# Nine pairs of chunk 1 moved into the arrival of W, and ternary w_fc loaded by groups in the first feed-forward chunk

**Profile.** How to read it: one execution, slowest core, us unless ns; L and a number is a source line. 1 busy time by engine, 2 the same in 40 slices (tenths; PEclk the granted TensorE clock), 3 DMA queues, 4 the chain that set the end, 5 groups by cost and what they waited for, 6 DMA issues and landing times.

```text
span 3193.9 us, 47258 instructions; the slowest of 8 cores (3151.8 to 3193.9 us)
## 1 busy us (share of the span) xinstructions
PE 3065.2 (96%) x18205; PEld 1811.2 (57%) x18308; DVE 1410.5 (44%) x2022; ACT 1241.3 (39%) x1874; POOL 222.6 (7%) x342
## 2 busy tenths in 40 slices
PE   3799999999999699999999999999999999999997
PEld 2599888998998344444444444444444444444443
DVE  2354446666665210100577675000454454454454
ACT  3455565555553356666544444433111111111111
POOL 0000000000001000000000000000000000000000
PEclk9899999999999789999999999999999999999999
DMA  9888877878877955655678785334433333333231
GB/s 274 281 257 236 247 241 219 252 208 243 250 225 206 241 168 171 193 171 178 184 222 237 218 246 171 100 131 142 155 121 119 104 114 119 103 121 119 96 124 70
DMA packets 301487, 580.95 MB, mean 182 GB/s; under 512 B 148688, under 2 KB 194896, under 8 KB 283984
## 3 DMA queue, kind: packets, MB, share of 16 engines
q1 hardware_dynamic: 271280, 435.30, 46.4%
q0 software_dynamic: 29984, 142.62, 12.6%
HBM read 406.41 MB, written 137.89 MB: 170 GB/s over the span
## 4 chain that ended last, share of the span: by engine, by line
PE 87%; DMA 6%; SPq 2%; DVE 2%; issue 1%; ACT 1%; POOL 0%; DVEq 0%; ACTq 0%; POOLq 0%
PE psA L107 70%; PE psB L107 15%; DMA slab<-wfc 2%; SPq L103 2%; PE psB L139 1%; DMA xr<-W 1%; DVE st L95 1%; DMA xn1T<-xn 1%; DMA slab<-W 1%; ACT xn L87 1%; DMA xr<-x 0%; DMA x_s<-xr 0%; DMA xnT<-xn 0%; DMA xin<-x 0%; ACT vt L87 0%
## 5 line engine op out<-in xcount | busy, mean ns | idle before, releaser
L107 PE MATMUL psA<-xn1T,wq 128*128 128x512 bf16 x5017 | 1124.1, 385 | 27.2 <-DMA xn1T<-xn 21.5
L107 PE MATMUL psA<-xnT,wt 128*128 128x256 bf16 x8192 | 928.6, 276 | 71.8 <-DMA xnT<-xn 32.2
L107 PEld LDWEIGHTS psA<-xnT,wt 128*128 128x128 bf16 x8192 | 808.4, 99 | 177.0 <-issue 77.3
L107 PEld LDWEIGHTS psA<-xn1T,wq 128*128 128x128 fp8e4 x5120 | 506.6, 99 | 643.0 <-issue 98.0
L87 ACT ACTIVATE rbuf<-psA,am_fc 128x512 f32<-128x512 f32 x320 | 219.7, 686 | 553.3 <-PE psA L107 550.1
L107 PE MATMUL psA<-w,hs 128*128 128x512 fp8e4 x1600 | 349.9, 379 | 0.0
L107 PE MATMUL psB<-w,hs 128*128 128x512 fp8e4 x1600 | 349.9, 379 | 0.0
L135 DVE TENSOR_TENSOR_SCAN hTr<-gt,hTr,vt 128x256 f32<-128x256 f32 x224 | 167.8, 749 | 274.9 <-ACT vt L87 272.7
L95 DVE BATCH_NORM_STATS2 st<-xin 128x6 f32<-128x512 f32 x252 | 154.8, 677 | 279.5 <-DMA xin<-x_s 272.1
L107 PEld LDWEIGHTS psA<-w,hs 128*128 128x128 bf16 x1600 | 156.6, 98 | 188.8
L107 PEld LDWEIGHTS psB<-w,hs 128*128 128x128 bf16 x1600 | 156.6, 98 | 188.8
(11 more groups left out here) (55 smaller groups left out, 1752.2 us busy)
## 6 DMA issues: line engine op xcount, KB each, us to landing
slab<-wfc SPq DMA_DIRECT2D x160, 512.0 KB, 6.6
slab<-wpj SPq DMA_DIRECT2D x160, 512.0 KB, 5.1
h_s<-hst POOLq DMA_DIRECT2D x80, 512.0 KB, 4.0
pc<-h_s SPq DMA_DIRECT2D x64, 640.0 KB, 5.1
xr<-x POOLq DMA_DIRECT2D x32, 1024.0 KB, 7.1
x_s<-xr POOLq DMA_DIRECT2D x32, 1024.0 KB, 7.2
xin<-x_s SPq DMA_DIRECT2D x32, 1024.0 KB, 6.3
xb<-x_s SPq DMA_DIRECT2D x64, 512.0 KB, 4.3
```

Of the source, the lines that this page charges most:

```text
L107: return lambda e: e.matmul(*a, **k)
```

**Old kernel.**

| what | value |
|---|---|
| time, median of 3 runs | 3170.88 us (3165.0 to 3171.24) |
| profiled execution, its own time | 3195.55 us |
| profiled execution, span of the slowest core (core 0) | 3193.9 us |
| spans of the cores | 3151.8 to 3193.9 us |
| PE busy | 3065.2 us, 96% of the span |
| DVE busy | 1410.5 us, 44% |
| ACT busy | 1241.3 us, 39% |
| chain that ended last: PE, DMA | 87%, 6% of the span |

**Computes.**

```python
x = L0_attn_x                                    # (16, 2048, 2048)
# first block: gates and values, a scan along the sequence
params = einsum('btc,dc->btd', layernorm(x), W) + b      # W (4096, 2048)
gates, values = sigmoid(params[..., :2048]), tanh(params[..., 2048:])
h[t] = gates[t] * h[t-1] + values[t]
x = x + layernorm(h)
# second block: ternary weights, w_fc (5120, 2048), w_proj (2048, 5120)
a = max(mean(|w|), 1e-5); q = 1 if w > 0.7*a, -1 if w < -0.7*a, else 0; w_t = q * a
f = square(relu(einsum('bsd,hd->bsh', layernorm(x), w_t_fc)))
x = x + layernorm(einsum('bsh,dh->bsd', f, w_t_proj))
```

**Patch.** Chunk 0's loop also computes pair j - 7 of chunk 1 in each of its pairs 7 to 15, so that nine pairs of chunk 1 are done in it; a shorter loop does the other seven. The 25 h tiles this needs are the ring of 22 and three in the place of the ternary staging tiles, which are idle then; one more pair of gate and value tiles and a second buffer for x lie over the slabs. Steps of `rows`, `ln2` and `PREP` are dealt out anew: `PREP` begins in chunk 2 and takes 16 steps a chunk, instead of 14, in its first pass. Two of the ten groups of ternary w_fc are loaded in the last chunk of stage A, at pairs 11 and 13, and the other eight in the first chunk of stage F, at h tiles 1, 5, ..., 29; group g is first read at h tile 4g.

```diff
@@ -191,6 +191,16 @@
         y = [sb(cp, f"y{i}", [P, C], F32) for i in range(2)]
         hs1 = sb(cp, "hs1", [P, HH, P], BF16)
         cp.close()
+
+
+        cw = contextlib.ExitStack()
+        sb(cw, "gap0", [P, 12 * 1024], FP8)
+        xr2 = sb(cw, "xr2", [P, C], F32)
+        gt2 = sb(cw, "gt2", [P, CHA], F32)
+        vt2 = sb(cw, "vt2", [P, CHA], F32)
+        sb(cw, "gap1", [P, 10 * 1024], FP8)
+        hTx = sb(cw, "hTx", [P, 3, CHA], F32)
+        cw.close()
         sb(est, "below", [P, 35 * 1024], FP8)
 
         psA = [est.enter_context(nc.psum_tensor(f"psA{i}", [P, 512], F32)) for i in range(4)]
@@ -207,6 +217,8 @@
         NHT = 22
         hTr = sb(ra, "hTr", [P, NHT, CHA], F32)
         ra.close()
+        gt.append(gt2)
+        vt.append(vt2)
 
         rf = contextlib.ExitStack()
         xn1T0 = sb(rf, "xn1T0", [P, KC, CHF], BF16)
@@ -232,7 +244,7 @@
         d_w = slots("d_slab", NW)
         d_xin = slots("d_xin", 1)[0]
         d_tr = slots("d_tr", 2)
-        d_xr = slots("d_xr", 1)[0]
+        d_xr = slots("d_xr", 2)
         d_xb = slots("d_xb", 2)
         d_st = slots("d_st", 2)
         d_q7 = slots("d_q7", 2)
@@ -498,10 +510,21 @@
 
 
         hT_mark = {}
-        hT_free = [None] * NHT
-        gv_free = [None, None]
-
-        def gemm1(k, j):
+        NX = 3
+        hT_free = [None] * (NHT + NX)
+        gv_free = [None, None, None]
+        gv_at, ngv = {}, [0]
+
+        def hid(k, j):
+
+            n = k * NP + j
+            return NHT + n if n < NX else (n - NX) % NHT
+
+        def hT(k, j, a, b):
+            i = hid(k, j)
+            return hTr[:, i, a:b] if i < NHT else hTx[:, i - NHT, a:b]
+
+        def gemm1(k, j, third=False):
 
             b = ring["A"] % 4
             ring["A"] += 1
@@ -520,7 +543,9 @@
             wt_read[j] = t
             if j == NP - 1:
                 xnT_free[k % 2] = t
-            n = j % 2
+            n = 2 if third else ngv[0] % 2
+            ngv[0] += not third
+            gv_at[k, j] = n
             t1 = ACT.do(op.activation(out=gt[n][:, :], in_=bankA[b][:, 0:CHA], func=AF.Sigmoid,
                                       bias=bT[:, j:j + 1]), t, t_const, gv_free[n])
             t = ACT.do(op.activation(out=vt[n][:, :], in_=bankA[b][:, CHA:2 * CHA], func=AF.Tanh,
@@ -529,14 +554,13 @@
             return t
 
         def scan(k, j, t):
-            n, i = j % 2, (k * NP + j) % NHT
+            n, i = gv_at[k, j], hid(k, j)
             if k % (SEQ // CHA) == 0:
                 init, t0 = 0.0, None
             else:
-                p = ((k - 1) * NP + j) % NHT
-                init, t0 = hTr[:, p, CHA - 1:CHA], hT_mark[k - 1, j]
+                init, t0 = hT(k - 1, j, CHA - 1, CHA), hT_mark[k - 1, j]
             t = DVE.do(op.tensor_tensor_scan(
-                out=hTr[:, i, :], data0=gt[n][:, :], data1=vt[n][:, :], initial=init,
+                out=hT(k, j, 0, CHA), data0=gt[n][:, :], data1=vt[n][:, :], initial=init,
                 op0=ALU.mult, op1=ALU.add), t, t0, hT_free[i])
             gv_free[n] = t
             hT_mark[k, j] = t
@@ -546,10 +570,10 @@
         def trans(k, tt, pairs):
 
             for j in pairs:
-                i = (k * NP + j) % NHT
+                i = hid(k, j)
                 PE.wait(hT_mark[k, j], *(bank_free["B", b] for b in range(4)), t_const)
                 t = PE.do(op.transpose(
-                    psB[:, j * P:(j + 1) * P], hTr[:, i, tt * P:(tt + 1) * P], id32[:, :]))
+                    psB[:, j * P:(j + 1) * P], hT(k, j, tt * P, (tt + 1) * P), id32[:, :]))
                 t_trans[k, tt] = t
                 if tt == TA - 1:
                     hT_free[i] = t
@@ -560,8 +584,10 @@
                 if tt == TA - 1:
                     trans(k, tt, range(NP))
                     yield
-                t_x = POOL.dma(d_xr, op.dma_start(out=xr[:, :], in_=x_d[row]), free["xr"],
-                               slab_free[3], slab_free[4])
+                other = k == 0 and tt == 1
+                buf = xr2 if other else xr
+                before = slab_free[0:2] if other else [free["xr"], slab_free[3], slab_free[4]]
+                t_x = POOL.dma(d_xr[other], op.dma_start(out=buf[:, :], in_=x_d[row]), *before)
                 yield
                 t = t_trans[k, tt]
                 for j in range(4):
@@ -576,18 +602,21 @@
                     out=s1["nm2"][:, :], in0=sm["mv2"][:, 0:1], scalar=-1.0, in1=s1["rs2"][:, :],
                     op0=ALU.mult, op1=ALU.mult), t, free["nm2"])
                 t = DVE.do(op.scalar_tensor_tensor(
-                    out=xr[:, :], in0=psB[:, :], scalar=s1["rs2"][:, :], in1=xr[:, :],
+                    out=buf[:, :], in0=psB[:, :], scalar=s1["rs2"][:, :], in1=buf[:, :],
                     op0=ALU.mult, op1=ALU.add), t_x)
                 for b in range(4):
                     bank_free["B", b] = t
                 free["rs2"] = t
                 yield
-                t = ACT.do(op.activation(out=xr[:, :], in_=xr[:, :], func=AF.Identity,
+                t = ACT.do(op.activation(out=buf[:, :], in_=buf[:, :], func=AF.Identity,
                                          bias=s1["nm2"][:, :]), t)
                 free["nm2"] = t
                 DVE.wait(tn)
-                x1_mark[row] = free["xr"] = POOL.dma(
-                    d_st[0], op.dma_start(out=x1_d[row], in_=xr[:, :]), t)
+                x1_mark[row] = POOL.dma(d_st[other], op.dma_start(out=x1_d[row], in_=buf[:, :]), t)
+                if other:
+                    slab_free[0] = slab_free[1] = x1_mark[row]
+                else:
+                    free["xr"] = x1_mark[row]
                 yield
 
 
@@ -861,10 +890,49 @@
             if j == 6:
                 step(back)
 
-        for k in range(NA):
+
+        AHEAD = 9
+        for j in range(NP):
+            step(ROWS, {0: 2, 1: 2, 2: 2, 3: 2, 12: 1, 13: 1, 14: 1}.get(j, 0))
+            step(wl, 2)
+            if j >= 13:
+                trans(0, 0, range(11) if j == 13 else [j - 3])
+            tv = gemm1(0, j)
+            scan(0, j, tv)
+            if j >= NP - AHEAD:
+                tv = gemm1(1, j - (NP - AHEAD))
+                scan(1, j - (NP - AHEAD), tv)
+        back = ln2(0)
+        late = []
+        for j in range(AHEAD, NP):
+            n = j - AHEAD
+            step(ROWS, {0: 2, 2: 2, 3: 1}.get(n, 0))
+            if n == 0:
+                trans(0, 0, [13, 14, 15])
+            step(back, {0: 1, 1: 1, 2: 2, 3: 1, 4: 1, 5: 1, 6: 1}.get(n, 0))
+            if n == 2:
+                gv_free[2] = slab_free[2]
+            tv = gemm1(1, j, third=(n == 2))
+            late.append((j, tv))
+            if n == 2:
+                step(back)
+            if n >= 2:
+                for m, tv in late:
+                    scan(1, m, tv)
+                late = []
+            if n == 2:
+                slab_free[2] = gv_free[2]
+        q_free = [t_trans[0, 1]] * 3
+        back = ln2(1)
+
+        for k in range(2, NA):
             last = k == NA - 1
             for j in range(NP):
-                if k > 0:
+                if k == 2 and j < 3:
+                    if j == 2:
+                        trans(1, 0, range(NP))
+                    step(back, j == 0)
+                else:
                     back_slot(k - 1, j)
                 if j >= 13:
                     trans(k, 0, range(11) if j == 13 else [j - 3])
@@ -874,20 +942,16 @@
                     step(ROWS, {2: 2, 3: 1, 4: 2, 6: 1, 7: 1, 8: 2, 10: 1, 11: 1, 12: 2}.get(j, 0))
                 elif j in (1, 2, 3, 4, 7, 8, 9, 10) or k == NA - 2 and j in (12, 13, 14):
                     step(ROWS)
-                if k == 0:
-                    step(wl, 2)
-                elif phase[0] != "tern":
-                    if j not in (2, 8):
-                        step(PREP)
+                if phase[0] != "tern":
+                    step(PREP)
                 elif j in (0, 2, 5, 6, 9, 11, 12, 13, 14, 15):
                     step(PREP)
-                if last and 5 <= j < 15:
-                    wq_load(j - 5)
+                if last and j in (11, 13):
+                    wq_load((j - 11) // 2)
                 tv = gemm1(k, j)
                 if half[0]:
                     step(PREP)
-                if k > 0:
-                    back_late(j)
+                back_late(j)
                 scan(k, j, tv)
             back = ln2(k)
         drain(PREP)
@@ -902,6 +966,8 @@
                         a_end = (PE.sem, PE.n), (DVE.sem, DVE.n), (ACT.sem, ACT.n)
                 if ht >= 2 and ht % 2 == 0 and ht <= 32:
                     step(ROWS)
+                if q == 0 and ht % 4 == 1 and ht < 32:
+                    wq_load(2 + ht // 4)
                 if q < NF - 1:
                     prep_steps(PREP2, 0.64)
                 else:
```

**After the run.** Change in run time: -0.66%.

| | before | after |
|---|---|---|
| time, median | 3169.49 us | 3148.97 us |
| ratio, 95% interval | | 0.9934 (0.9914 to 0.9953) |
| profiled execution, its own time | 3195.55 us | 3145.42 us |
| spans of the cores in it | 3151.8 to 3193.9 us | 3124.1 to 3143.9 us |

The change takes 0.66%, about 21 us, where the prediction forecast 50. Executions in which the cores of one die ran at a lower clock are left out of every ratio in this document (one of the four behind the median after is such; the other three took 3145.42 to 3150.95 us).

What follows compares the result with a forecast made beforehand. The prediction took TensorE to bound the kernel almost everywhere, with gaps at W's arrival and the passage to the feed-forward stage. Its terms, 19 + 20 + 11 = 50 us, gave 3121 us, range 3090 to 3150.

Steps and rivals of the forecast that it cites:

- early pairs filling TensorE's gaps while W arrives: Arrival of W: nine pairs moved into gaps, 25 us of 31 expected to vanish, 6 us to come back, net 19 us.
- loading eight of the ten groups of ternary w_fc in stage F: Passage to the feed-forward stage: eight of ten loads leave the DMA crowd, 20 of 28 us of waits expected to go.
- a better clock behind the passage to stage F: After the passage: clock 0.81 for long; half of 0.19 of some 120 us counted as gain, about 11 us.
- the tail of chunk 1: Only seven pairs to free h tiles, load x twice and transpose rows 4 and 5; 6 us taken for this and w_fc's wait.
- 39.5 us of gaps against 31 us of work: Arrival of W: TensorE waits 26.6 us for VectorE's casts and 12.9 for ScalarE's; nine pairs are 31 us of TensorE.
- the right chain: After the early pairs: first slab of w_fc waits for the store of row 1, ScalarE's evictions behind it; within 6 us.
- The 28 us of waits: Passage to the feed-forward stage: TensorE stands 21.5 us for transposed rows and 6.5 us for a residual add.
- No wait of TensorE for a late group of w_fc: First feed-forward chunk: each moved load has about seven h tiles of lead, so no new wait was expected.

**Why the prediction was right in direction and wrong in size.**

The prediction was faster, 3121 us, from three terms: 19 us from early pairs filling TensorE's gaps while W arrives, 20 us from loading eight of the ten groups of ternary w_fc in stage F, and 11 us from a better clock behind the passage to stage F. The kernel took 3148.97 us, 0.9934 (0.9914 to 0.9953) of before, just inside the upper end of the range (3150), with more than half of the forecast gain missing. What was gained, 21 us, comes mostly from the loads: alone they gave 15 us, the early pairs alone 8. Of the 29 us that are missing, 11 are in the early pairs (8 us, not 19), 11 in the clock (nothing, where 11 were counted) and 5 in the loads (15, not 20); the parts measured alone add up to 23 and not 21, within their intervals. The early pairs fell short because the two tiles of 128 rows of x that they multiply, rows 2 and 3, had to be made ready ahead of pair 7 of chunk 0, at which they begin: W was held back by it, and pair 7 came 12 us later. Of the 31 us of moved work 17.6 vanished, not 25, and the tail of chunk 1 took 9 back, not 6. The clock term was read from an execution that was not typical.

**The step that failed first: 39.5 us of gaps against 31 us of work.** The prediction set the sum of all waits for W against the work moved, as if any gap could take any of it. The early pairs begin at pair 7, so they can fill only gaps behind it: on core 4, the slowest with the change, these were 23.3 us and became 1.9. Ahead of pair 7 the waits grew from 16.8 to 30.8 us. There VectorE stood 23.8 us for the statistics of row 2, with casts of W behind it, and each row's transpose held SyncE's queue, which also issues W, for 7.5 us. The kernel before made one of the two rows ready there, beginning one pair later; its two transposes held the queue for 8.8 and 9.0 us, one of them behind pair 7. The Trainium skill, page "TensorE: Matmul & The Clock Gate", section "Architectural detail: the array is 16× 32×32, not 1× 128×128", says that VectorE and ScalarE take their instructions strictly in order; this trace agrees: two casts that VectorE did at 31.1 and 32.5 us before the change came behind that wait, at 47.9 and 48.5.

In the mean of the cores pair 7 began at 84.2 us before and at 96.2 with the change, and ahead of it the two programs differ only in when the row steps come and in where three h tiles lie. The stretch in which chunk 0 and the nine pairs are done then ended at 162.8 us, where chunk 0 alone had ended at 149.0. So of 31.4 us (nine pairs at 3.49) 17.6 vanished, where 25 were forecast. On core 4 it was 165.6 us against 152.9, and 18.7 vanished.

With rows 2 and 3 left out altogether, chunk 1 multiplying a copy of chunk 0's rows, pair 7 began at 76.8 us, chunk 2 reached its pair 13 at 232.0 us in the mean of the cores, against 247.5 with the change and 255.7 before, and the kernel took 3130.45 and 3139.47 us, where the kernel before took 3174.3 beside it. That shows that the rows, and not W's own arrival, set the end of this stretch. It is no measure of the 12 us alone, as the kernel before carries these rows too: 7.4 of the 19.4 us at pair 7 it pays as well. Dealing the same row steps to later pairs that still lie ahead of pair 7 did nothing (0.9934 again, pair 7 at 96.8 us): the starved stretch moved with them. Which part the held casts and which the held queue have in the 12 us is open.

**The tail of chunk 1: 6 us expected, 9 measured in the mean, about 12 on the slowest core.** On that core, from 165.6 us to the transposes at pair 13 of chunk 2 at 252.7 us, lie 20 pairs and 51 transposes, 75 us of work (69.8 and 5.6, at 3.49 and 0.11 each), and 87 passed; in the mean of the cores 85 did. The prediction had named the right chain, a store ahead of w_fc's first slab and ScalarE behind it, and mis-sized it, beside a load of x that came late. Issuing that load earlier shrank its wait of TensorE from 2.7 to 4.8 us to 0.5 us on every core, and the time did not fall (0.9971, 0.9941 to 1.0000): on the slowest core ScalarE then stood 12 us for the slab, and TensorE 4.9 us for ScalarE. With w_fc begun later too, chunk 2's mark came at 244.6 us, and the time was 0.9933 (0.9908 to 0.9958) of before: what was won there was lost again by the start of stage F. Why is open.

**The loads of w_fc: mechanism right, 20 us expected, 15 measured.** Alone they made the kernel 0.9952 (0.9937 to 0.9968) of before. The passage, from the last chunk's pair 13 to the first product of stage F, fell from 30.5 to 19.4 us in the mean. The 28 us of waits behind the forecast were those of core 0, whose passage of 38.9 us was the longest of the eight; core 4 had waits of 7.1 and 3.4. No wait of TensorE for a late group of w_fc showed in stage F, as forecast.

**The second step that failed, the clock: 11 us expected, nothing measured.** The prediction took the clock of 0.81 in stage F for a consequence of the passage. In that execution cores 0 and 1 had it and the other six ran at 1.00 from 1090 to 1190 us, core 5 among them, which had waited 18.6 us at the passage. Stage F and the rest took 2093 us on six cores before and 2091 to 2093 on all after; only cores 0 and 1 of that execution were 22 to 25 us longer, and that execution took 3195.55 us where the timed ones took 3165.0 to 3171.24. There was nothing to win back in a typical execution. The profiled execution with x loaded first had such a stretch too, 0.81 from 260 to 400 us on cores 4 and 5, in stage A, with no gap of TensorE in it; the two cores then began stage F at 1085.1 and 1071.6 us, the other six at 1043.4 in the mean. What brings it on is open.

The early pairs alone were measured at 0.9974 (0.9956 to 0.9992) of before, with chunk 2's pair 13 reached 8.2 us earlier and a passage of 31.4 us.

**What to carry to other kernels.**

A gap can be filled only by work whose inputs are there: before setting idle time against work to be moved, split it at the moment from which that work can run, and charge what brings its inputs forward, above all when they pass through the same queue and the same engine as the transfer that causes the gap. Where the profiled execution stands off from the timed ones, as 3195.55 us from 3170.88 did here, read a wait or a clock on several cores before it becomes a term. And a wait on a chain with others right behind it may give nothing when it goes alone, as the load of x issued earlier did.

**What the runs showed of the hardware that was not expected.**

One transpose of a row issued by SyncE kept its queue 7.3 to 9.0 us on core 4, before and after, with the DMA engines busy (share 0.90 to 1.12), and 1.34 us in the changed kernel at 162 us (share 0.29 from 160 to 170 us). It is not W alone: at 176.8 us, with W gone but the engines at 1.02 again, the next one took 5.36. What it waits for inside these microseconds no run here shows.

Two cores of a die ran at a granted clock of 0.81 for over 100 us while the other two ran at 1.00: cores 0 and 1 from 1090 to 1190 us in the execution before, cores 4 and 5 from 260 to 400 us with x loaded first. At 0.81 a core did 154 or 155 products of chunk 2 and later in 20 us, at 1.00 185.
